# 72 dummy products ahead of TensorE's data instead of 36

## The edit

The number of dummy products that TensorE issues ahead of its first step is 72 instead of 36. The loop that uses it is unchanged.

```diff
--- before.py
+++ after.py
@@ -26,7 +26,7 @@
     SM[_name] = (SMW, _count)
     SMW += _count
 SM_FIRST = SM["ob"][0]
-WARM = 36
+WARM = 72
```

## What the kernel has to compute

```python
# layer 0: x attends to concat(ctx, x)
q  = (x @ q_w + q_b)                        # 64 tokens, 16 heads of 16
kv = concat([ctx, x], axis=1) @ kv_w + kv_b # 128 tokens
a  = softmax(mask(q k^T / 16)) v
a  = rmsnorm(a @ out_w + out_b + x, postnorm_w)
x  = gelu(a @ mlp_w1 + mlp_b1) @ mlp_w2 + mlp_b2 + x

# layer 1: per sample, 8 heads, 256 x 256 scores
xn = layernorm_all(x) * gamma + beta
q, k, v = Wq xn + bq, Wkv ctx + bkv         # in heads of 64 channels
y  = softmax(q k^T / sqrt(64)) v
out = x + Wo y + bo
```

## Where the time went without the edit

| what | value |
|---|---|
| runs of before | 107.87, 122.15, 107.8 us (median 107.87) |
| profiled execution, its own time | 108.61 us |
| its span, slowest core (core 4) | 106.8 us |
| spans of cores 0 to 7 | 103.9, 106.0, 104.2, 103.7, 106.8, 104.3, 104.6, 105.5 us |
| TensorE busy (PE) | 100.9 us, 94% of the span |
| chain that ended last | PE 65%, ACT 14%, DVE 11%, DMA 5% |

### One profiled run, no edit

One profiled execution on the slowest core, in us unless ns is written; L12 is line 12 of the kernel. 1 busy time (PEld: TensorE's weight loads), 2 busy tenths in 40 slices (PEclk: granted clock), 3 DMA queues, 4 the chain that ended last, 5 costly groups with the idle time before them and its releaser, 6 DMA issues.

```text
span 106.8 us, 2212 instructions; the slowest of 8 cores (103.7 to 106.8 us)
## 1 busy us (share of the span) xinstructions
PE 100.9 (94%) x832; PEld 76.7 (72%) x832; DVE 70.2 (66%) x149; ACT 72.7 (68%) x263; POOL 39.1 (37%) x43
## 2 busy tenths in 40 slices
PE   6849999999999999999999999999999999999990
PEld 6747349885547599897888887675996668767850
DVE  0016325999993241083799798976699999997901
ACT  0013024998997596429999999898748959998320
POOL 1000000379436002002005975789500598159100
PEclk9999999999999999999999999999999999999999
DMA  2999999910000000000000000000000001000001
GB/s 25 302 233 312 311 324 341 322 52 3 6 0 3 0 0 6 0 0 0 0 0 0 6 0 0 3 0 0 6 0 0 0 0 49 6 0 0 0 0 49
DMA packets 1881, 6.30 MB, mean 59 GB/s; under 512 B 208, under 2 KB 592, under 8 KB 1616
## 3 DMA queue, kind: packets, MB, share of 16 engines
q1 hardware_dynamic: 1872, 6.18, 18.6%
HBM read 5.92 MB, written 0.26 MB: 58 GB/s over the span
## 4 chain that ended last, share of the span: by engine, by line
PE 65%; ACT 14%; DVE 11%; DMA 5%; POOL 1%; issue 1%; SPq 0%
PE bank L369 51%; ACT probs L853 11%; PE bank L556 10%; DMA wq<-in_wq 5%; DVE nm L718 5%; DVE probs L730 4%; PE bank L433 4%; ACT probsT L861 2%; POOL probs L904 1%; ACT q1T L838 1%; ACT kT L754 1%; DVE rs L725 1%; DVE q1T L708 1%; DVE probsT L737 1%; PE bank L459 1%
## 5 line engine op out<-in xcount | busy, mean ns | idle before, releaser
L904 POOL TENSOR_TENSOR probs<-probs,rs 128x512 f32<-128x512 f32 x24 | 27.0, 1150 | 21.1 <-DVE rs L725 21.1
L853 ACT ACTIVATE probs<-bank,nm 128x256 f32<-128x256 f32 x64 | 29.6, 489 | 2.5 <-DVE nm L718 1.8
L718 DVE TENSOR_REDUCE nm<-bank 128x2 f32<-128x512 f32 x32 | 20.6, 678 | 0.9 <-PE bank L369 0.8
L556 PE MATMUL bank<-small,probs 128*128 128x128 f32 x128 | 16.1, 277 | 0.3 <-DVE probs L730 0.2
L556 PEld LDWEIGHTS bank<-small,probs 128*128 128x128 f32 x128 | 14.0, 142 | 2.7 <-POOL probs L904 1.1
L369 PE MATMUL bank<-k1T,q1T 64*128 64x256 f32 x128 | 15.6, 386 | 0.0
L369 PE MATMUL bank<-probsT,Vp 128*64 128x256 f32 x128 | 14.9, 383 | 0.0
L880 POOL TENSOR_TENSOR E<-E,rs 128x512 f32<-128x512 f32 x6 | 6.2, 1042 | 23.1 <-DVE rs L632 23.1
L853 ACT ACTIVATION_READ_ACCUMULATOR probs<-bank,nm 128x1 f32 x64 | 14.1, 220 | 0.0
L369 PEld LDWEIGHTS bank<-k1T,q1T 64*128 64x128 f32 x128 | 12.2, 186 | 2.3 <-issue 0.7
L775 ACT ACTIVATE E<-bank,nm 128x128 f32<-128x128 f32 x32 | 11.3, 405 | 2.0 <-DVE nm L626 2.0
(11 more groups left out here) (90 smaller groups left out, 132.4 us busy)
## 6 DMA issues: line engine op xcount, KB each, us to landing
w<-in_w SPq DMA_DIRECT2D x2, 1024.0 KB, 17.0
l1w<-in_l1w SPq DMA_DIRECT2D x1, 640.0 KB, 10.3
wo<-in_wo SPq DMA_DIRECT2D x1, 576.0 KB, 8.0
hT<-in_hT SPq DMA_DIRECT2D x1, 512.0 KB, 4.6
CX<-in_ctx SPq DMA_DIRECT2D x1, 512.0 KB, 11.3
xq<-in_xq SPq DMA_DIRECT2D x1, 512.0 KB, 12.5
wq<-in_wq SPq DMA_DIRECT2D x1, 256.0 KB, 5.4
wk<-in_wk SPq DMA_DIRECT2D x1, 256.0 KB, 6.5
```

What stands on the lines that cost most here:

```text
L556: t = e.transpose(pb[:, a:a + 128], probs[:, ring(i, j), qh, kh * 128:(kh + 1) * 128], sm("ident"))
L718: e.tensor_reduce(nm1[:, ring(i, j), :], bank[place["S", i, j]][:, :].rearrange("p (q t) -> p q t", q=2), AX.X, ALU.max, negate=True).then ...
L853: t = e.activation(probs[:, k, qh, :], bank[place["S", i, j]][:, qh * 256:(qh + 1) * 256], ACT.Exp, bias=nm1[:, k, qh:qh + 1], scale=1.0, ...
L904: e.tensor_tensor(probs[:, k, :, :], probs[:, k, :, :], rs1[:, k, :].unsqueeze(2).to_broadcast([128, 2, 256]), ALU.mult).then_inc(pool_ste ...
```

## Expected

TensorE's own chain of dummies, Q, then K was taken to bound the kernel up to about 15 us. Core 4's 2.0 us saving gave 104.8 plus 1.8, near 106.6 us; expecting 1.4 us on the median, it predicted 106.4 us (105.4 to 107.7).

## Measured

New time over old: 1.136, so slower.

The median went from 114.72 us (107.87, 122.15, 107.8 and 121.56 us) to 123.62 us (123.55 to 123.69). The ratio is 1.136, with a 95% interval of 1.104 to 1.167: slower. Each ratio here compares only executions within 1.5% of the fastest of their kernel in which neither half of the chip (cores 0 to 3, cores 4 to 7) was over 1% longer than the other; for this one they are 121.69 and 123.27 us, two more executions of the kernel after in which cores of both halves had lost clock, against 107.8 and 107.87 us. The fall of the granted clock is the result.

What follows compares the result with a forecast made beforehand.

Steps and rivals of the forecast that it cites:

- the late rise of the clock: Core 4's TensorE stays at the lower clock through Q and part of K; K ends 2.87 us after core 0's.
- The added dummies end near 7.5 us and K near 13.1 us on core 4: Core 4: added dummies take about 2.6 us, Q 1.97 and K 3.70 us, ending 2.0 us earlier than before.
- On core 0, whose clock was high already, nothing changes up to the end of K: Core 0: dummies end near 6.5 us, Q near 8.5 us; K waits until 8.55 us for wk anyway: no change.
- The slowest core would then be near 104.8 us: Span of the slowest core after K ends 2.0 us earlier on core 4: near 104.8 us.
- the 106.6 us of the sum: Whole kernel: slowest core's 104.8 us plus 1.8 us by which the profiled execution's time exceeds its span.
- The strongest way to the slow side: Core 4's clock stays low: 72 dummies end at 8.95 us, Q starts 2.2 us later; 0.05 for over 2% slower.

## Review

### Why the prediction was wrong

The forecast was 106.4 us, 1.4 us faster. The kernel took 123.62 us. Like executions compared, 121.69 and 123.27 us against 107.8 and 107.87 us of the kernel before, it took 1.136 times as long (1.104 to 1.167).

**The main cause.** With 72 dummies in place of 36, all eight cores stream the real data of Q and K (the first two projections) at the full clock at nearly the same time, and near the end of K, at 12 to 14 us, the granted clock of some cores falls to 0.81 and stays there. A core that falls takes 119.9 to 121.8 us, one that doesn't 104.3 to 104.9 us, and the slowest core is the time. This is shown on one chip: the kernel with 72 dummies took 123.41 us, with some cores fallen in 6 of 6 executions, the kernel with 36 took 108.50 us with none fallen in 13, and the one without dummies took 108.44 us with none in 10. With 72 dummies and zeros streamed through Q and K instead of their input, it took 106.89 us and none fell in 5. So on that chip it takes both, the 72 dummies and the real data in Q and K; neither the dummies by themselves nor a busy TensorE is enough. That the dummies act by bringing Q and K to the full clock on all cores is the reading that fits the traces, and it was not tested by itself. On the chip of the result the kernel before was itself long in two of four executions (122.15 and 121.56 us); no trace of these was kept, and their times are those of a fall. In the profiled execution four cores fell, and the other four went on with the same work at 1.00 for some 90 us: where the clock was not lost near K, the rest of the kernel did not bring it down.

The Trainium skill, "TensorE: Matmul & The Clock Gate", Part 1, has a peak-current limiter that takes a whole die (four cores) to a 13/16 clock once three of its cores run dense matmuls, holds it while the load lasts, and is not tripped by all-zero operands. The level (0.81) agrees with the traces here, and so do the zeros, which were needed only in what Q and K stream. The whole die does not: in one execution with 72 dummies cores 2 and 3 went through it at a mean clock of 0.83 while cores 0 and 1 stayed at 1.000. Nor are three dense cores enough: in the kernel before, cores 0, 2 and 3 ran Q at full pace (1.97 us), all of cores 0 to 3 ran dense products from 11 us on, and their granted clock was 1.00 to the end. Nor was it always held: on one chip it came back after some 4 us with TensorE as busy as before.

**Step by step.**

- *On the slowest core, core 4, the late rise of the clock costs time, and more dummies remove that.* Right. With 72 dummies Q took 1.94 us in place of 3.75 us on core 4, and 1.94 to 1.95 us on every core.
- *The added dummies end near 7.5 us and K near 13.1 us on core 4.* Right in mechanism, 0.3 us too late in both: 7.21 and 12.79 us.
- *On core 0, whose clock was high already, nothing changes up to the end of K.* Off by 0.3 us: its dummies ended at 7.30 us, not 6.5 us, and K at 12.56 instead of 12.25 us.
- *The slowest core would then be near 104.8 us.* This step failed. It holds for cores that keep their clock (104.3 to 104.9 us), and the kernel with zeros streamed through Q and K, at 106.89 us on another chip, is close to the 106.6 us of the sum. But the sum took for granted that the work behind K goes on at a clock of 1.000 as in the trace before. On half the cores it went on at 0.81, and that work took 107.4 us on core 0, where it took 92.0 us on core 4, which kept its clock.
- *The strongest way to the slow side is that the clock doesn't rise: 110.1 us.* It named the wrong risk. The clock rose everywhere, and by the reading above that was the trouble. The warning stood in the times before: an execution of 122.15 us beside two of 107.8 us says that something could already cost this kernel 14 us. With even a share of executions hit by it, a change that raises TensorE's early load ought to have had this as its first rival.

**What stays open.** Which property of the full-clock stretch matters, that no pause lies ahead of it or that no core is behind the others. In the traces kept, each fall near the end of K was among four cores (0 to 3, or 4 to 7) that all ran Q at the full clock, and groups with a slower core in Q (2.51 to 3.78 us) had none; that is a pattern, not a test, since groups of four full-clock cores kept their clock too, as cores 4 to 7 of the profiled execution with 72 dummies did. Holding Q back until K's weights had landed made a pause of up to 2.8 us. It did not prevent the fall on one chip (cores fell at 14 to 15 us, after pauses of 0.1 to 1.9 us) and went with 10 of 11 executions without a lasting fall, 109.69 us in the median, on another; 72 dummies without it were run on neither. Nor is it separated whether the added dummies matter only by the clock that they bring, or also by their own load ahead of the real data. With the 36 added ones on a 32x32 corner of the array, four cores still fell on one chip, but there a fallen clock came back in 4 to 5 us and the unchanged kernel was not run. The chip has a share as well: the same chip once showed a 122.23 us execution with no dummies at all. The run with zeros also changed the values of the scores computed from Q and K. In the profiled execution of the result these are not needed for a fall: cores 1 and 0 fell at 12.0 and 12.2 us, and no core had ended K before 12.56 us. In the trace kept from the chip where 72 dummies took 123.41 us the falls came at 13.6 and 13.8 us, behind K, so there the scores are not excluded.

### What to carry to other kernels

Making TensorE reach its full clock sooner paid about 2 us at the start on a late core here, but on eight cores it also lined them up at the full clock on real data, and a granted clock of 0.81 from there on cost 15 us. Before trusting such a change, read the granted clock of every core through the first dense stretch and behind it, on more than one execution. A spread of 107.8 and 122.15 us in the times before is a finding to be explained, not noise to be set aside. If warm-up is wanted, count in how many executions a core falls: with 36 dummies or none the kernel took 108.5 us on the chip where 72 made it 123.4 us.

### What the runs showed of the hardware

The clock falls on pairs of cores: 0 and 1, 2 and 3, 4 and 5, 6 and 7 fell together in every execution with a lasting fall of the unchanged 72-dummy kernel, with one pair, two, three or all four. In the two traces kept of it the cores of a pair fell 0.2 us apart (12.0 and 12.2 us, 12.6 and 12.8 us, 13.6 and 13.8 us). The data streamed matter: with 72 dummies on one chip, zeros in Q and K kept the clock at 1.00 where the real input brought it to 0.81.

A core could get a stretch at 0.50 (core 2 with 72 dummies, 17 to 20 us) right behind a run of one-column products, through which TensorE had been busy all the time. It is a thing apart from the fall to 0.81: in the kernel with zeros in Q and K core 7 had a mean clock of 0.70 from 15 to 20 us and took 106.6 us beside 104.0 to 104.7 us on the others.

The granted clock is also given as 1.00 for the first products of a core that run at half pace: on core 4 Q took 3.75 us with 36 dummies and 1.94 us with 72, and the record has 1.00 for both stretches. There the length of a known product tells more than the clock's record.
